# A Griffin-style layer on eight cores: three GpSimd operations of the first chunk on VectorE, and a weight ring of nine slots

## The diff under test

In chunk 0 the operations xbh = igs * y, the carry's copy and gg = gg * h of each recurrence unit are issued on VectorE rather than GpSimd, and so are the four odd tiles' multiplies of the first normalization. Other chunks keep them on GpSimd. The ring has nine slots rather than ten; slot 9 is not used in chunk 0.

```diff
--- before.py
+++ after.py
@@ -161,7 +161,7 @@
     ones_r = sb("ones_r", [1, 128], F32)
     cb = sb("cb", [128, 3], F32)
     rb_sb = sb("rb_sb", [128, T], F32)
-    RING = 10
+    RING = 9
     ring = sb("ring", [128, RING * H], BF16)
     ring_f32 = ring.bitcast(F32)
 
@@ -389,7 +389,8 @@
                      e.tensor_mul(o, i, psum[1][:, :]),
                      reads=[t_diff[j % 2], t_ps[1]], writes=[t_xn[j]])
             else:
-                P.op("gpsimd", lambda e, o=xnv(j, 1, T + 1), i=rot(diff2, j):
+                P.op("vector" if cc == 0 else "gpsimd",
+                     lambda e, o=xnv(j, 1, T + 1), i=rot(diff2, j):
                      e.tensor_mul(o, i, rb_sb[:]),
                      reads=[t_diff[j % 2], t_rb], writes=[t_xn[j]])
         for j in range(ND):
@@ -488,7 +489,8 @@
                  b=rot(beta2, j):
                  e.scalar_tensor_tensor(o, i, 1.0, b, ALU.add, ALU.mult),
                  reads=[t_ti[j], t_beta[j % 2]], writes=[t_igs[j % 3]])
-            P.op("gpsimd", lambda e, o=rot(xbh2, j), i=rot3(igs2, j),
+            pe_ = "vector" if c == 0 else "gpsimd"
+            P.op(pe_, lambda e, o=rot(xbh2, j), i=rot3(igs2, j),
                  y=tile(y_bf, j): e.tensor_mul(o, i, y),
                  reads=[t_igs[j % 3], t_y[j]], writes=[t_xbh[j % 2]])
             P.op("vector", lambda e, o=rot3(igs2, j), a=rot3(alpha2, j),
@@ -496,10 +498,10 @@
                  e.tensor_tensor_scan(o, a, b, i, ALU.mult, ALU.add),
                  reads=[t_alpha[j % 3], t_xbh[j % 2], t_hc],
                  writes=[t_igs[j % 3]])
-            P.op("gpsimd", lambda e, o=hc[:, j:j + 1],
+            P.op(pe_, lambda e, o=hc[:, j:j + 1],
                  i=rot3(igs2, j)[:, T - 1:T]: e.tensor_copy(o, i),
                  reads=[t_igs[j % 3]], writes=[t_hc])
-            P.op("gpsimd", lambda e, o=tile(gg_bf, j), h=rot3(igs2, j):
+            P.op(pe_, lambda e, o=tile(gg_bf, j), h=rot3(igs2, j):
                  e.tensor_mul(o, o, h),
                  reads=[t_igs[j % 3]], writes=[t_gg[j]])
 
```

## What the kernel has to compute

```python
xn = layernorm(x)
# branch 1
gate, u = xn @ Wg.T, xn @ Wi.T
y = causal_conv4(u) + conv_b
ig = sigmoid(y @ lru_Wi.T + lru_bi)
rg = sigmoid(y @ lru_Wg.T + lru_bg)
alpha = exp(-8 * softplus(lam) * rg)
beta = sqrt(1 - alpha**2 + 1e-6)
h[t] = alpha[t] * h[t-1] + beta[t] * ig[t] * y[t]
a = (gelu(gate) * h) @ Wo.T
# branch 2
x_prev = shift(xn)
xr = mu_r * xn + (1 - mu_r) * x_prev
xk = mu_k * xn + (1 - mu_k) * x_prev
f = sigmoid(xr @ W_r) * (relu(xk @ W_k)**2 @ W_v)
out = x + a + f
```

## The kernel as it stood

| | us |
|---|---|
| two runs | 2021.03 and 2232.16 |
| the profiled execution's own time | 2031.46 |
| its span, slowest core (core 4) | 2029.9 |
| spans of the eight cores | 2009.7 to 2029.9 |
| TensorE busy | 1535.2 (76%) |
| VectorE busy | 884.1 (44%) |
| ScalarE busy | 731.6 (36%) |
| GpSimd busy | 428.8 (21%) |
| TensorE busy, 0 to 500 us | 252.0 |
| TensorE idle for VectorE's casts, 0 to 460 us | 118.5 |
| TensorE idle for GpSimd's casts, 0 to 460 us | 99.7 |

### Its profile

The page is one execution under the profiler, slowest core; times in us unless marked ns, Lnnn a source line. Parts: engine busy times, 40 slices in busy tenths (PEclk is TensorE's granted clock), DMA queues, the critical chain, the costliest instruction groups (busy, mean ns, idle before and its releaser), DMA issues.

```text
span 2029.9 us, 22589 instructions; the slowest of 8 cores (2009.7 to 2029.9 us)
## 1 busy us (share of the span) xinstructions
PE 1535.2 (76%) x6179; PEld 635.0 (31%) x6304; DVE 884.1 (44%) x1176; ACT 731.6 (36%) x1110; POOL 428.8 (21%) x604
## 2 busy tenths in 40 slices
PE   2457334558979799679968898779967996879886
PEld 0122111213423244224423343324423442334332
DVE  7531126233326560565236461656046532656115
ACT  2111331301363233641374135432374136423452
POOL 1233222231021200420031211220032103120122
PEclk7789656657988899789989899889978998989998
DMA  4569423548532465236533464236523653335441
GB/s 131 171 201 307 134 89 118 193 143 276 167 109 79 119 188 157 66 99 202 162 93 96 145 200 119 74 109 207 159 67 108 192 166 104 96 118 169 135 119 66
DMA packets 117259, 286.78 MB, mean 141 GB/s; under 512 B 13712, under 2 KB 13712, under 8 KB 117136
## 3 DMA queue, kind: packets, MB, share of 16 engines
q1 hardware_dynamic: 93456, 228.69, 38.9%
q10 hardware_dynamic: 17280, 31.46, 4.5%
q0 software_dynamic: 6400, 25.17, 3.1%
HBM read 243.33 MB, written 41.94 MB: 141 GB/s over the span
## 4 chain that ended last, share of the span: by engine, by line
PE 55%; issue 12%; DVE 10%; ACT 9%; POOL 6%; DMA 6%; ACTq 1%; DVEq 0%; POOLq 0%; SPq 0%
PE pb L291 52%; POOL xbh L492 4%; DVE igs L489 2%; DVE igs L496 2%; ACT alpha L476 1%; DMA ring<-lwg 1%; ACT beta L482 1%; DVE scr L523 1%; ACT beta L479 1%; PE pb L350 1%; POOL ring L270 1%; PE pb L354 1%; ACTq L580 1%; DVE scr L426 1%; ACT scr L511 1%
## 5 line engine op out<-in xcount | busy, mean ns | idle before, releaser
L291 PE MATMUL pb<-y_bf,ring 128*128 128x512 bf16 x2256 | 517.5, 389 | 39.6 <-POOL ring L270 20.4
L291 PE MATMUL pb<-xn_bf,ring 128*128 128x512 bf16 x1509 | 349.8, 388 | 49.5 <-POOL ring L270 20.3
L291 PEld LDWEIGHTS pb<-y_bf,ring 128*128 128x128 bf16 x2304 | 228.0, 100 | 333.1 <-issue 85.2
L489 DVE SCALAR_TENSOR_TENSOR igs<-ti_hf,beta 128x512 f32<-128x512 f16 x96 | 73.8, 769 | 455.1 <-ACT beta L485 454.9
L291 PE MATMUL pb<-ka_bf,ring 128*128 128x512 bf16 x501 | 164.8, 490 | 138.2 <-DVE scr L523 95.6
L291 PE MATMUL pb<-xk_bf,ring 128*128 128x512 bf16 x502 | 150.8, 456 | 134.7 <-ACT scr L511 72.9
L492 POOL TENSOR_TENSOR xbh<-igs,y_bf 128x512 f32<-128x512 f32 x96 | 110.6, 1152 | 608.5 <-DVE igs L489 608.5
L291 PEld LDWEIGHTS pb<-xn_bf,ring 128*128 128x128 bf16 x1536 | 150.9, 99 | 247.3 <-issue 82.5
L415 ACT ACTIVATE u_bf<-pb 128x512 bf16<-128x512 f32 x96 | 55.5, 600 | 418.6 <-PE pb L291 376.5
L496 DVE TENSOR_TENSOR_SCAN igs<-alpha,hc,xbh 128x512 f32<-128x512 f32 x96 | 123.2, 1284 | 163.0 <-POOL xbh L492 163.0
L291 PE MATMUL pb<-gg_bf,ring 128*128 128x512 bf16 x752 | 179.8, 398 | 13.3 <-DVE ring L270 7.2
(11 more groups left out here) (69 smaller groups left out, 1361.7 us busy)
## 6 DMA issues: line engine op xcount, KB each, us to landing
ring<-lwi_s SPq DMA_DIRECT2D x84, 384.0 KB, 3.4
ring<-lwg_s SPq DMA_DIRECT2D x84, 384.0 KB, 3.3
ring<-wi_s SPq DMA_DIRECT2D x84, 256.0 KB, 3.3
ring<-wg_s SPq DMA_DIRECT2D x84, 256.0 KB, 2.6
ring<-wo_s SPq DMA_DIRECT2D x56, 384.0 KB, 3.1
out<-x_sb ACTq DMA_DIRECT2D x64, 256.0 KB, 3.1
x_sb<-x ACTq DMA_DIRECT2D x56, 256.0 KB, 7.8
ring<-wr_s SPq DMA_DIRECT2D x56, 256.0 KB, 3.4
```

The lines of the kernel that those rows point to most:

```text
L291: return e.matmul(p[:, :], rsv[:, kh * 128:(kh + 1) * 128], v, start=st, stop=sp)
L489: e.scalar_tensor_tensor(o, i, 1.0, b, ALU.add, ALU.mult),
```

## A guess before measuring

Chunk 0's two weave stages were taken as bound by a cycle through four engines. Savings of 23 and 15 us, less about 4 for the normalization, net 34, were to bring 2021 us to 1988, range 1974 to 2008.

## On the chip

New time over old: 0.9815, so faster.

The changed kernel took 1990.49 us (median of 11 runs, 1981.12 upwards) and the kernel before 2030.41 us (median of 10). Some runs of either kernel are disturbed, and the ratio, 0.9815 with a 95% interval of 0.9782 to 0.9848, is taken from the undisturbed ones alone. The changed kernel is 1.85% faster, some 37 us.

The account below looks back on a forecast made before the run.

Parts of the forecast that it names:

- this cycle: Chunk 0's two weave stages: GpSimd cast, TensorE multiply, ScalarE and VectorE, GpSimd multiply, VectorE scan, then the next casts.
- The time: Whole kernel: 1988 us from 2021, range 1974 to 2008; chance of a change within 2% 0.70, over 2% faster 0.27.
- First weave: Chunk 0's key blocks: 17.2 us a pair, 9.5 less; two pairs and some 4 us at the last unit give 23.
- Second weave: Chunk 0's value blocks: cast 0.8, group 3.6, twice residual 1.5 and unit 3.7, gaps: about 15.3 a pair, 15 less.
- The normalization: First normalization: its four multiplies, now serial on VectorE, cost about 4 us.
- The ring: One slot fewer in chunk 0 costs nothing: a weight lands in 3.4 us, covered many times by nine matmul groups.
- The way to slower, GpSimd's stores waiting for VectorE's casts: Chunk 0 weaves: late even casts would make VectorE's extra work pure loss, about 2035 us; over 2% slower 0.03.
- The rival explanation, that the operations are faster on VectorE: Chunk 0 units, posed with the experiments: faster multiply alone gains 20 us or more, order alone 0 to 5; no chance given.

## Looking back

### Why the prediction was right

The main cause of the outcome is the place of GpSimd's weight casts in its queue during chunk 0. In the two weave stages there, two weight blocks are multiplied by TensorE (two groups) for every two recurrence units, a pair; VectorE casts one block of the pair and GpSimd the other. Before, GpSimd's cast stood behind a unit's operations, which waited for ScalarE and VectorE, so that TensorE's two groups of a pair ran one after the other with a whole unit between them. With the change GpSimd's queue holds only casts and stores in these stages, and the two groups run back to back. A kernel in which no operation changed its engine, and only these casts were planned ahead of the unit, was as fast: ratio 0.9804 (0.9786 to 0.9821) to the kernel before, against 0.9815 (0.9782 to 0.9848) for the change.

The prediction named this cycle and forecast that the two groups would run back to back. Its steps one by one:

- **The time.** Forecast were 1988 us, 33 less than the 2021 it started from, and a change within 2% as the likeliest; measured were 1990.49 us and 1.85% less, some 37 us. Right, but close to the edge: the interval, 1.52% to 2.18%, reaches beyond 2%. That the time in us is so near is partly luck: the median of the kernel before was 2030.41 us, so the start of the forecast was some 9 us too low and the gain some 4 us too small, and the two offset each other in part.
- **First weave: 23 us less, at 17.2 us a pair.** Right: 85.9 us became 62.0, which is 23.9 less, at 17.0 us a pair instead of 26.7. The terms held one by one: group 3.6 us; from the group's start to VectorE's first operation of the first unit 239.88 - 231.69 = 8.2 us, as forecast; to that of the second unit 4.3 us more, where 4.4 was forecast; 3.65 us from there to VectorE's cast behind the unit, where 3.7 was forecast; and 0.83 for the cast and gaps, where 0.9 was. Two pairs at 9.7 us leave 4.5 for the end of the stage, where some 4 was forecast.
- **Second weave: 15 us less, at 15.3 us a pair.** The mechanism was right and the size a little low: 67.3 us became 49.5, which is 17.8 less, at 14.4 us a pair. From one VectorE cast to the next the trace has 0.83 to TensorE's start, 3.47 until its result is read, twice 1.40 for the residual and twice 3.64 for the unit, in all 14.4 us, with nothing between them. So the 0.5 us allowed for gaps was too much, and the other terms were rounded up by some 0.4. Three pairs at 5.9 us less are 17.8 us.
- **The normalization: 4 us lost.** Not borne out. VectorE reached the step behind the normalization, the token shift, 3.0 us later (36.76 instead of 33.77 us), but was only 1.4 us behind one tile later. With the normalization and the ring changed alone the kernel took 1.0009 times the time before (0.9996 to 1.0021), which is between 0.8 us less and 4.3 us more: neither a loss nor its size is clear of the noise.
- **The ring: nothing.** Nothing speaks against it: the run just named has the nine slots in it. Behind 460 us no wait of TensorE is ended by a weight's DMA on any core of the changed kernel; with ten slots the kernel before has up to 1.6 us of such waits on a core, and the kernel with only the unit's first multiply moved up to 5.7. The ring's price was not measured apart from the normalization's.
- **The way to slower, GpSimd's stores waiting for VectorE's casts.** The waits are there (12.05 and 14.33 us before two stores of the first weave), but they end with the cast of the pair's first block, and GpSimd's own cast follows 0.5 us behind the store's start. It is done at 233.67 us, while TensorE is still busy with the first group (231.69 to 235.28), so nothing on the path is delayed.
- **The rival explanation, that the operations are faster on VectorE.** They are, 0.69 for 1.14 us, but with that multiply alone on VectorE the ratio to the kernel before was only 0.9962, some 8 us of the 37.

### What to carry to other kernels

When an engine with little work (here GpSimd, 21% busy) ends the waits of the bottleneck, look at what stands ahead of the releasing instruction in its own queue: if that waits for other engines, and the releasing instruction doesn't, the order can be the cost and not the work, as it was here: with only the order changed, the kernel gained as much (ratio 0.9804). Then there are two remedies, to move the blocking work elsewhere or to issue the release ahead of it, and the second needs no engine to take on more. Count pairs or rounds of such a cycle, not operations: moving the two multiplies of 1.14 and 1.17 us and a small copy was worth 5.9 to 9.7 us for every two units.

### What was not expected of the hardware

VectorE and GpSimd were both slower where they worked side by side in the kernel before, which can have made the normalization's move cheaper than forecast. VectorE's timeline there, at the end of the first normalization:

```profile
34.57 1.55 DVE L401 SCALAR_TENSOR_TENSOR xr_bf<-diff,cv_sb,xn_bf 128x512 bf16<-128x512 f32 x1
36.05 1.52 DVE L405 SCALAR_TENSOR_TENSOR xk_bf<-diff,cv_sb,xn_bf 128x512 bf16<-128x512 f32 x1
37.49 0.68 DVE L397 TENSOR_TENSOR diff<-xn_bf 128x512 f32<-128x512 bf16 x1
38.27 0.75 DVE L401 SCALAR_TENSOR_TENSOR xr_bf<-diff,cv_sb,xn_bf 128x512 bf16<-128x512 f32 x1
```

and GpSimd's over the same time:

```profile
31.80 1.26 POOL L393 TENSOR_TENSOR xn_bf<-diff,rb_sb 128x512 bf16<-128x512 f32 x1 [0.94 <-DVE diff L385]
34.00 1.58 POOL L393 TENSOR_TENSOR xn_bf<-diff,rb_sb 128x512 bf16<-128x512 f32 x1 [0.94 <-DVE diff L385]
35.53 1.50 POOL L270 CAST ring<-ring 128x1024 bf16<-128x1024 f32 x1
```

The same VectorE operation takes 1.55 us beside GpSimd's work and 0.75 us without; GpSimd's multiply takes 1.58 rather than 1.26 us and its cast 1.50 rather than 1.05. Each seems to have waited until the other's instruction was through. The Trainium skill states such a rule ("SBUF — State Buffer", section Who interferes with whom): a VectorE instruction with two inputs in SBUF and a GpSimd instruction that reads SBUF exclude each other, and the later one blocks in full. The trace fits it in size: two VectorE operations are 0.8 us longer each, less than the GpSimd instructions beside them take by themselves, 1.05 and 1.26 us. In the changed kernel the same operations take 0.75 and 0.74 us, and 0.75 both in the kernel with the normalization and the ring alone changed; in the kernel with the units alone changed, where GpSimd keeps its share of the normalization, they take 1.55 and 1.52 us as before. So the slowing comes and goes with GpSimd's work beside it; that the shared access to SBUF is the reason is not shown by any run here.
